# A selective scan in tiles of 4 states by 32 channels instead of 1 state by 128 channels

### What is the reference?

```python
xz = x @ in_W.T
xi, z = jnp.split(xz, 2, axis=-1)
xc = silu(causal_depthwise_conv4(xi) + conv_b)
x_dbl = xc @ xproj_W.T
dt = softplus(x_dbl[..., :16] @ dt_W.T + dt_b)
Bm, Cm = x_dbl[..., 16:32], x_dbl[..., 32:48]
A = -exp(A_log)
# for each time t:
dA = exp(dt_t[..., None] * A)                       # (batch, 512, 16)
h = dA * h + (dt_t * x_t)[..., None] * B_t[:, None, :]
y = einsum('bdn,bn->bd', h, C_t)
# after the scan
y = (y + xc * D) * silu(z)
y = y @ out_W.T
```

### Which lines change?

A step is now 4 states by 32 channels: partition 32k + r holds channel r of a group of 32 channels and the k-th of four states. The 64 steps remain: 4 tiles, 4 values of q, 4 groups of 32 channels c. `dt` and `dt * x` are written to DRAM and come back with each group of 32 channels copied four times (`dt_s`, `dtx_s`); B and C come as 4 rows of 32 partitions each. Each B tile serves four steps: TensorE copies it into PSUM (`b_ps`), VectorE makes `u` for steps 0 and 1 of each four into PSUM, and GpSimd makes `u` for steps 2 and 3 in SBUF, one instruction for both. The sums use a 128 x 32 weight (`fold`: four 32 x 32 identities), and the four steps of a group write the four partition groups of `y`, which has one buffer where it had two.

```diff
-dtx_ps = [bank("dtx_ps0"), bank("dtx_ps1")]
-u = [bank("u0"), bank("u1")]
-y = [bank("y0"), bank("y1")]
+b_ps = [bank("b_ps0"), bank("b_ps1")]
+u_vec = bank("u_vec")
+da_pool = [bank("da_pool0"), bank("da_pool1")]
+y = bank("y")
...
+def load_spread(win, i, off):
+    sp.wait_ge(s_kept[i], win.at(s_kept[i], 32, off - 1))
+    used, which = (i - 2, off) if i >= 2 else (i + 2, off - 1)
+    sp.wait_ge(s_scan, win.at(s_scan, NST * (used + 1), which))
+    e = win.d if off == 0 else win.nd
+    for dst, src, loaded in ((dt_s, a["dt_d"], s_dt_s), (dtx_s, a["dtx_d"], s_dtx_s)):
+        v = src[e, i].rearrange("r c t -> r (c t)")
+        sp.dma_start(dst[:, i % 2, :, :].rearrange("p c t -> p (c t)"),
+                     v.unsqueeze(0).broadcast_to([4, SUB, 4 * T])).then_inc(loaded[i % 2], 16)
...
+# GpSimd: u of steps 2 and 3 of group g, made after p of group g - 2
+def times_b(win, g, off):
+    ...
+    nc.gpsimd.tensor_tensor(u_pool[:, at:at + 2, :], dtx_s[:, i % 2, 2:4, :],
+                            b_rows[:, e, q:q + 1, :].broadcast_to([P, 2, T]), ALU.mult).then_inc(s_u, 1)
...
 # VectorE: u of steps 0 and 1 of each four
-nc.vector.tensor_tensor(u[s % 2][:, :], dtx_ps[i % 2][:, :], b_rows[:, n, :], ALU.mult).then_inc(s_u, 1)
+dve.wait_ge(s_scan, win.at(s_scan, VEC_STEPS[k - 1] + 1, 0 if k else -1))
+nc.vector.tensor_tensor(u_vec[:, :], b_ps[s // 4 % 2][:, :], dtx_s[:, i % 2, s % 4, :],
+                        ALU.mult).then_inc(s_u_vec, 1)
...
 for s in range(STEPS):
-    if s == 0:
+    if not by_pool(s):
         times_b(win, s)
-    if s + 1 < STEPS:
-        times_b(win, s + 1)
     scan(win, s)
...
+# TensorE
+def b_to_psum(win, g, off):
+    ...
+    nc.tensor.matmul(b_ps[g % 2][:, :], ident[:, :], b_rows[:, e, g % 4, :],
+                     start=True, stop=True).then_inc(s_b_ps, 1)
...
-for n in range(2):
-    mm = nc.tensor.matmul(y[i % 2][:, :], ident[:, :], p[:, 2 * (j % SUMS) + n, :],
-                          start=False, stop=(m == MS - 1 and n == 1))
+for c in range(4):
+    mm = nc.tensor.matmul(y[SUB * c:SUB * (c + 1), :], fold[:, :], p[:, 4 * (g % P_GROUPS) + c, :],
+                          start=False, stop=(q == 3))
```

More of the change, by code:

```diff
@@ L31, with by_pool @@
 RING = 8
-SUMS = 2
-DA_RING = 6
+P_GROUPS = 2
+U_RING = 2
+DA_VEC, DA_POOL = 3, 2
+SUB = P // 4
+def by_pool(s):
+    return s % 4 >= 2
+VEC_STEPS = [s for s in range(STEPS) if not by_pool(s)]
+POOL_STEPS = [s for s in range(STEPS) if by_pool(s)]
+VEC_K = {s: k for k, s in enumerate(VEC_STEPS)}
+POOL_K = {s: k for k, s in enumerate(POOL_STEPS)}
 def table(*entries):
@@ L54 @@
-GATE_SLOTS = {3: 3, 19: 0, 35: 1, 51: 2}
+    (5, "X0"), (8, "V0"), (10, "X1"), (13, "V1"), (15, "X2"), (18, "V2"), (20, "X3"), (23, "V3"), (24, "SX"),
+    (27, "XP"), (30, "L0"), (30, "L1"), (30, "L2"), (30, "L3"), (41, "Z0"), (42, "Z1"), (43, "Z2"), (44, "Z3"),
+    (46, "SZ"))
+DVE_SLOTS = table((31, "dx0"), (33, "dx1"), (35, "dx2"), (37, "dx3"))
+GATE_SLOTS = {5: 3, 21: 0, 37: 1, 53: 2}
 GATE_AT = {3: 1, 0: 2, 1: 3, 2: 4}
 POOL_SLOTS = table(
-    (1, "hs0"), (5, "hl2"), (13, "hs1"), (17, "hl3"), (21, "hs2"), (25, "hs3"), (51, "hl0"), (51, "hl1"))
@@ L59 @@
[L59 to L66, removed]
@@ L67 @@
-MOE_POOL = table((3, "a1"), (5, "a2"), (9, "e1"), (9, "r1"), (21, "p1"), (25, "p2"), (60, "e2"), (60, "r2"))
-OWN = ("dt2", "dt3", "L2", "L3", "Q1", "Q2", "Q3", "dx1", "dx2", "dx3")
+    (3, "hs0"), (8, "hl2"), (8, "hs1"), (13, "hl3"), (13, "hs2"), (18, "hs3"), (51, "hl0"), (51, "hl1"))
+MOE_PE = table((17, "tr"), (19, "lg"), *[(s, f"up{g}") for g, s in enumerate((21, 24, 27, 30, 32))], (34, "ct"),
+               *[(s, f"cb{g}") for g, s in enumerate((44, 46, 48, 50))], *[(53 + k, f"dn{k}") for k in range(5)])
@@ new lines @@
+MOE_ACT = table((22, "xt"), (26, "h0"), (26, "h1"), (29, "h2"), (29, "h3"), (30, "sp"), (32, "h4"), (32, "h5"),
+                (35, "h6"), (35, "h7"), (37, "h8"), (39, "ct"), (46, "SH"))
+MOE_DVE = table((9, "b0"), (9, "b1"), (9, "v0"), (9, "v1"), (13, "n0"), (13, "n1"), (21, "lg"), (22, "q1"),
+                (22, "q2"), (23, "q3"), (24, "q4"), (25, "q5"), (26, "q6"), (28, "q7"),
+                *[(s, f"m{g}") for g, s in enumerate((46, 48, 50, 52))], (60, "s2"),
+                (60, "b2"), (60, "b3"), (61, "v2"), (61, "v3"), (63, "n2"), (63, "n3"))
@@ L73, in places @@
+MOE_POOL = table((3, "a1"), (5, "a2"), (9, "e1"), (9, "r1"), (31, "p1"), (33, "p2"), (61, "e2"), (61, "r2"))
 def places(slots):
     names = [name for s in sorted(slots) for name in slots[s]]
-    late = [name for name in names if name in OWN]
-    soon = [name for name in names if name not in OWN]
-    return {name: k + 1 for part in (late, soon) for k, name in enumerate(part)}
+    return {name: k + 1 for k, name in enumerate(names)}
 PE_AT, ACT_AT, DVE_AT, POOL_AT = (places(x) for x in (PE_SLOTS, ACT_SLOTS, DVE_SLOTS, POOL_SLOTS))
@@ L124, in build @@
         dt = sb("dt", [P, NT, T])
[L125 to L129, removed]
+        b_rows = sb("b_rows", [P, 2, 4, T])
+        c_rows = sb("c_rows", [P, 4, T])
+        spread = sb("spread", [P, 2, 2, 4, T])
+        dt_s, dtx_s = spread[:, 0, :, :, :], spread[:, 1, :, :, :]
+        da_vec = sb("da_vec", [P, DA_VEC, T])
+        u_pool = sb("u_pool", [P, 2 * U_RING, T])
         h = sb("h", [P, RING, T])
-        p = sb("p", [P, 2 * SUMS, T])
+        p = sb("p", [P, 4 * P_GROUPS, T])
         state = sb("state", [P, 2, STEPS])
@@ L193, in build @@
         s_pe, s_act, s_dve, s_pool = sem("s_pe"), sem("s_act"), sem("s_dve"), sem("s_pool")
-        s_pe_own, s_act_own, s_dve_own = sem("s_pe_own"), sem("s_act_own"), sem("s_dve_own")
         s_xload, s_fw, s_crow = sem("s_xload"), sem("s_fw"), sem("s_crow")
-        s_b = [sem(f"s_b{k}") for k in range(4)]
-        s_c = [sem(f"s_c{k}") for k in range(4)]
+        s_b, s_b_ps = sem("s_b"), sem("s_b_ps")
+        s_c = [sem(f"s_c{q}") for q in range(4)]
+        s_kept = [sem(f"s_kept{i}") for i in range(NT)]
+        s_dt_s = [sem("s_dt_s0"), sem("s_dt_s1")]
+        s_dtx_s = [sem("s_dtx_s0"), sem("s_dtx_s1")]
         s_w1, s_w2l = sem("s_w1"), sem("s_w2l")
@@ L202, in build @@
         s_set_pe, s_set_act, s_set_dve, s_set_pool = (sem(f"s_set_{e}") for e in ("pe", "act", "dve", "pool"))
[L204 to L210, removed]
+        PER = {id(s_exp): STEPS, id(s_u_vec): len(VEC_STEPS), id(s_u): GROUPS, id(s_scan): STEPS, id(s_mul): PAIRS,
+               id(s_sum): GROUPS, id(s_b_ps): GROUPS, id(s_keep): GROUPS, id(s_gate): NT, id(s_proj): NT,
+               id(s_staged): NT, id(s_pe): len(PE_AT), id(s_act): len(ACT_AT), id(s_dve): len(DVE_AT),
+               id(s_pool): len(POOL_AT), id(s_xload): 16, id(s_fw): 16, id(s_crow): 16, id(s_b): 16,
+               id(s_store[0]): 32, id(s_store[1]): 32, id(s_w1): 16, id(s_w2l): 16}
+        PER.update({id(x): 16 for x in s_c})
+        PER.update({id(x): 32 for x in (*s_kept, *s_dt_s, *s_dtx_s)})
         for x in (set0, set1):
@@ L293, in _ @@
                 sp.sem_inc(q, 64)
-            for q in (*s_b, *s_c, s_xload, s_fw, s_crow):
+            for q in (s_b, *s_c, s_xload, s_fw, s_crow):
                 sp.sem_inc(q, 16)
+            for q in s_kept:
+                sp.sem_inc(q, 32)
+            for q in (*s_dt_s, *s_dtx_s):
+                sp.sem_inc(q, 64)
             for q in (s_w1, s_w2l):
@@ L305, in put_rows, with load_b @@
                 sp.dma_start(a["bc"][win.nd], rows[0:2 * NST, :]).then_inc(s_crow, 16)
[L307 to L318, removed]
+            def load_b(win):
+                sp.wait_ge(s_crow, win.at(s_crow, 16))
+                sp.wait_ge(s_scan, win.at(s_scan, STEPS, -1))
+                src = a["bc"][win.nd, 0:NST, :].rearrange("(k q) t -> k (q t)", k=4)
+                sp.dma_start(b_rows[:, win.nd, :, :].rearrange("p q t -> p (q t)"),
+                             src.unsqueeze(1).broadcast_to([4, SUB, 4 * T])).then_inc(s_b, 16)
@@ new lines, in load_c, with keep_dt @@
+            def load_c(win, q):
+                sp.wait_ge(s_crow, win.at(s_crow, 16))
+                sp.wait_ge(s_mul, win.at(s_mul, PAIRS - 8 + 2 * q + 2))
+                src = a["bc"][win.nd, NST + q:2 * NST:4, :]
+                sp.dma_start(c_rows[:, q, :], src.unsqueeze(1).broadcast_to([4, SUB, T])).then_inc(s_c[q], 16)
+            def keep_dt(win, i):
+                sp.wait_ge(s_act, win.at(s_act, ACT_AT[f"L{i}"]))
+                sp.dma_start(a["dt_d"][win.nd, i].rearrange("r c t -> c r t"), dt[:, i, :]).then_inc(s_kept[i], 16)
@@ L331, in _ @@
             put_rows(w0)
+            load_b(w0)
+            for i in range(NT):
+                keep_dt(w0, i)
+            for i in range(NT):
+                keep_dtx(w0, i)
+                if i == 0:
+                    load_spread(w0, 0, 1)
+            for q in range(4):
+                load_c(w0, q)
             load_front(w0)
             sp.wait_ge(s_set_pe, 2 * NT)
-            for g in range(4):
-                load_bc(w0, g)
```

(134 more changed lines are left out.)

126 lines of the change are left out of this document (58 added, 68 removed), and 6 rows, old and new, of tables (ACT_SLOTS, PE_SLOTS).

### What did one profiled run look like?

How to read it: one execution, slowest core, us unless ns; L and a number is a source line. 1 busy time by engine, 2 the same in 40 slices (tenths; PEclk the granted TensorE clock), 3 DMA queues, 4 the chain that set the end, 5 groups by cost and what they waited for, 6 DMA issues and landing times.

```text
span 5134.7 us, 40898 instructions
## 1 busy us (share of the span) xinstructions
PE 4496.1 (88%) x11530; PEld 2188.3 (43%) x11530; DVE 4406.6 (86%) x5224; ACT 2516.7 (49%) x4119; POOL 2716.9 (53%) x1546
## 2 busy tenths in 40 slices
PE   6888888888999999999998999999899999987667
PEld 3333333334444444444444444444444444443455
DVE  3999999999999999999999999999998999999212
ACT  3555555555454555545455554445555444554121
POOL 1555555555555555555555555555555555555121
PEclk9999999999999999999999999999999999999777
DMA  3222222122223321222332122232222223321100
GB/s 131 91 91 89 90 90 82 72 83 86 97 108 118 117 100 73 93 97 108 117 116 93 73 101 97 108 117 116 89 87 90 97 108 117 117 89 40 53 17 21
DMA packets 110921, 472.12 MB, mean 92 GB/s; under 512 B 11467, under 2 KB 61653, under 8 KB 67174
## 3 DMA queue, kind: packets, MB, share of 16 engines
q1 hardware_dynamic: 110694, 469.52, 24.0%
HBM read 441.69 MB, written 27.79 MB: 91 GB/s over the span
## 4 chain that ended last, share of the span: by engine, by line
PE 55%; DVE 19%; issue 11%; ACT 9%; POOL 5%; DMA 1%; SPq 0%; DVEq 0%; POOLq 0%; ACTq 0%
PE y L968 19%; DVE h L774 15%; PE fb L877 8%; PE fb L868 6%; PE mb L955 5%; POOL p L629 4%; PE mb L925 3%; ACT da L520 3%; PE mb L892 2%; DVE u L762 2%; PE y L965 2%; PE fb L856 2%; PE fb L861 2%; PE mb L939 1%; ACT L453 1%
## 5 line engine op out<-in xcount | busy, mean ns | idle before, releaser
L629 POOL TENSOR_TENSOR p<-h,c_rows 128x1024 f32<-128x1024 f32 x1024 | 2409.9, 2356 | 1997.5 <-DVE h L774 1253.6
L774 DVE TENSOR_TENSOR_SCAN h<-da,state,u 128x512 f32<-128x512 f32 x2048 | 2599.8, 1270 | 83.3 <-ACT da L520 81.3
L968 PE MATMUL y<-p,ident 128*128 128x512 f32 x4104 | 2120.1, 645 | 354.8 <-POOL p L629 354.1
L762 DVE TENSOR_TENSOR u<-dtx_ps,b_rows 128x512 f32<-128x512 f32 x2048 | 1422.1, 696 | 64.6 <-DMA b_rows<-bc 4.8
L520 ACT ACTIVATE da<-dt,a_neg 128x512 f32<-128x512 f32 x2048 | 1382.1, 713 | 83.5 <-DVE h L774 82.0
L968 PEld LDWEIGHTS y<-p,ident 128*128 128x128 f32 x4104 | 801.0, 203 | 1355.8 <-issue 792.0
L484 ACT ACTIVATE state<-h,carry 128x4 f32<-128x4 f32 x512 | 152.3, 297 | 1097.4 <-DVE h L774 1097.3
L877 PE MATMUL fb<-x_t,fw 128*128 128x512 f32 x1024 | 520.1, 633 | 46.2 <-ACT zs L469 23.0
L868 PE MATMUL fb<-xi,fw 128*128 128x512 f32 x1024 | 460.9, 592 | 5.6 <-ACT xi L462 5.6
L877 PEld LDWEIGHTS fb<-x_t,fw 128*128 128x128 f32 x1024 | 210.9, 209 | 344.2 <-issue 284.6
L868 PEld LDWEIGHTS fb<-xi,fw 128*128 128x128 f32 x1024 | 193.8, 190 | 253.2 <-issue 242.9
(11 more groups left out here) (124 smaller groups left out, 2925.3 us busy)
## 6 DMA issues: line engine op xcount, KB each, us to landing
b_rows<-bc SPq DMA_DIRECT2D x128, 1024.0 KB, 4.7
c_rows<-bc SPq DMA_DIRECT2D x128, 1024.0 KB, 4.8
fw<-in_fw SPq DMA_DIRECT2D x33, 2048.0 KB, 8.6
wbuf<-in_w SPq DMA_DIRECT2D x49, 1152.0 KB, 7.2
x_t<-in_x_t SPq DMA_DIRECT2D x33, 512.0 KB, 3.8
part_b<-stage SPq DMA_DIRECT2D x68, 128.0 KB, 1.7
part_f<-stage SPq DMA_DIRECT2D x64, 128.0 KB, 1.7
large<-part_f SPq DMA_DIRECT2D x28, 256.0 KB, 5.0
```

The costliest lines, as they stand in the source:

```text
L629: nc.gpsimd.tensor_tensor(p[:, to:to + 2, :], h[:, at:at + 2, :], c_rows[:, n:n + 2, :], ALU.mult).then_inc(s_mul, 1)
L762: nc.vector.tensor_tensor(u[s % 2][:, :], dtx_ps[i % 2][:, :], b_rows[:, n, :], ALU.mult).then_inc(s_u, 1)
L774: nc.vector.tensor_tensor_scan(h[:, s % RING, :], da[:, at, :], u[s % 2][:, :], state[:, win.d, s:s + 1], ALU.mult, ALU.add).then_inc(s_sc ...
L968: mm = nc.tensor.matmul(y[i % 2][:, :], ident[:, :], p[:, 2 * (j % SUMS) + n, :], start=False, stop=(m == MS - 1 and n == 1))
```

### What were the times without the change?

| | |
|---|---|
| median of 3 runs | 5138.0 us |
| the profiled execution's own time, its span | 5136.5 us, 5134.7 us |
| busy TensorE | 4496.1 us, 88% |
| busy VectorE | 4406.6 us, 86% |
| busy GpSimd | 2716.9 us, 53% |
| busy ScalarE | 2516.7 us, 49% |
| scans on VectorE (L774) | 2048, 2599.8 us |
| `u` on VectorE (L762) | 2048, 1422.1 us |
| `p` on GpSimd (L629) | 1024, 2409.9 us |
| sums into `y` on TensorE (L968) | 4104 matmul records, 2120.1 us |
| DMA | 472 MB, 24% of its engines' span |
| chain that ended last | PE 55%, DVE 19%, issue 11%, ACT 9%, POOL 5% |

### What was expected?

VectorE and TensorE together were taken to bound the 64-step window, with GpSimd tightest after the change; 5138 - 32 x (146 - 132) gave 4690 us, 4480 to 5060 in 8 of 10 cases, faster 0.79.

### Did it help?

The edit cost 21.7% of the run time.

The kernel after takes 6249.4 us (median of 4 runs, 6236.3 to 6273.4) against 5138.2 us: the ratio is 1.2166, with a 95% interval of 1.2128 to 1.2204. It is 1111 us slower.

The account below looks back on a forecast made before the run.

Parts of the forecast that it names:

- VectorE sheds half of its `u`, 22 us a window, and falls to about 115: VectorE, per window with experts: half of the `u` removed, 32 x 0.695 = 22 us, from 135 busy to about 115.
- GpSimd rises to about 122 us a window: GpSimd, per window with experts: 16 more instructions of 2.356 us add 38 us to 84, making it the tightest engine.
- TensorE between 113 and 155 us, about 120 to 130, with partial overlap of the column groups: TensorE, per window: 137 before, 18 us of matmuls added, sums 58 us in series or 14 fully side by side.
- the strongest way named to the slower side: Rival: column groups run one after another, TensorE needs 155 us or more a window, about 5460 us; slower overall 0.18.
- TensorE's lower bound: TensorE's 113 us a window, if the four column groups of the sums run fully side by side.
- loop waits: GpSimd-VectorE loop, one buffer of `y` and B through TensorE add waits; window taken as 132 us, GpSimd's work about 122.
- the 132 taken: Forecast average length of a window in us, for all 32 windows, against 146 before.
- at 92%: GpSimd's forecast busy share of the 132 us window, as VectorE and TensorE had before the change.

### Why was the prediction wrong?

**The main cause: the new transfers use 4 of the 16 DMA engines.** The change brings `dt` and `dt*x` back from DRAM with each row block copied four times, and writes the copies as an outermost dimension of 4. In stretches with only these loads the profile shows a DMA share of 0.26 and 70 to 72 GB/s, where the broadcasts before ran at 0.66 to 0.77 and 278 to 314 GB/s. 2 MB a tile at 72 GB/s are, by estimate, some 29 us, four times a window; later issues on the one queue take 6 to 9 us instead of 0.5, and in a window with experts GpSimd stands about 26 us for the experts' inputs behind them. VectorE also waits 393.7 us over the run until `dt` has been written out. With the same bytes cut into four transfers of 32 partitions each, and nothing else changed, the time fell from 6249.4 to 5221.0 us: 1028 of the 1111 us lost. Cutting the loads of `dt` and `dt*x` alone gave 5375.4 us, cutting all others alone 5948.2.

Two later kernels are used below: the wide one, with every new transfer cut in four, and the wide one with pairs, in which ScalarE also does the four softpluses of a window two and two instead of four in a row (5129.3 us).

Point by point:

- *VectorE sheds half of its `u`, 22 us a window, and falls to about 115: right for the line, not everywhere for the engine.* The line fell from 1422.1 to 705.4 us, 22.4 a window at 32 windows. In windows without experts VectorE fell by just that, from 127 to 105 us (the wide one with pairs, rows below). In those with experts it fell only from 139 to 122: there the experts' `tensor_scalar` took 41 us of VectorE in four windows instead of 9.
- *GpSimd rises to about 122 us a window: right.* It was busy 124.5 of 190 us after, and 121 us a window with experts in the wide one with pairs.
- *TensorE between 113 and 155 us, about 120 to 130, with partial overlap of the column groups: right.* In the wide one with pairs it was busy 124 us in a window with experts, against 138 before. The overlap was nearer to full: eight records took 1.07 us instead of 3.60, a factor of 3.4; a lower granted clock (0.87 against 0.93 in those windows) took part of it back. The 2.38 times that the Trainium skill ("TensorE: Matmul & The Clock Gate", Measured speedup vs the span model) gives for three groups fit this. In series, which was the strongest way named to the slower side, the groups did not run; the time got worse for a reason that was not among the rivals.
- *Two sums, off by a little.* 135 less 22 is 113, not 115, and TensorE's lower bound is 137 + 18 - 58 + 14 = 111, not 113. The forecast uses neither.
- *The step that failed first: that loop waits would add about 10 us a window to GpSimd's 122, and nothing else be added.* The sum had no term for the transfers. The profile before gave the rate of a broadcast, the diff the bytes and the shape; the outermost 4 stood in the diff. The measured window with experts is 186 us instead of the 132 taken.
- *The step that failed second: that the engine with most work, GpSimd, would then run at 92% and set the window.* The wide kernel with pairs takes 5129.3 us, 0.2% under the kernel before, and all engines are at 79% or less. The two kinds of window part here. From one start to the next, those without experts (the first eight; 2 to 8 are averaged) fell from 134.6 to 128.2 us, under the 132 taken for all; those with experts (9 to 31), three quarters of all, did not fall, 151.9 against 150.2.

Busy time in four windows of each kind (length, TensorE, its weight loads, VectorE, ScalarE, GpSimd, granted clock, DMA share, GB/s), first of that kernel, then of the kernel before:

```profile
492.80:1004.80 512.00, 395.69 (x1170) 131.38 (x1169) 419.81 (x426) 280.72 (x444) 451.67 (x225) 0.85 0.50 124
2507.30:3107.40 600.10, 494.50 (x1592) 214.17 (x1592) 488.86 (x526) 307.36 (x496) 483.38 (x256) 0.87 0.49 129
```

```profile
491.80:1030.90 539.10, 452.19 (x1009) 188.13 (x1008) 509.27 (x553) 285.94 (x460) 309.34 (x160) 0.95 0.23 87
2368.30:2969.10 600.80, 553.10 (x1433) 269.35 (x1432) 554.09 (x654) 311.88 (x512) 339.56 (x192) 0.93 0.26 101
```

With experts no engine is busy more than 83% of the window. Without them GpSimd is at 88%, but does not set the window there either: with its 512 `u` instructions cut to 8 of 512 times, 1074 us less busy over the run, such a window still takes 128.2 us, and the whole kernel 5078.0. With the sums and the copies of B cut to 32 of 512 times on TensorE the kernel takes 5078.5. Each removal gave 51 us. The profile's balance says where the gain went: over the whole run VectorE is busy 3850.9 us of a 5131.2 us span instead of 4406.6 of 5134.7, 556 us less, and idle 1280 instead of 728, 552 us more.

These are the waits that took it over, in the groups of the wide kernel with pairs (count, busy, mean ns, idle before):

```profile
L862 DVE TENSOR_TENSOR_SCAN h<-da_vec,state,u_vec 128x512 f32<-128x512 f32 x1024 | 1310.3, 1280 | 126.8 <-ACT da_vec L581 3.8 <-DVE u_vec L842 1.9 <-ACT da_pool L581 0.5
L862 DVE TENSOR_TENSOR_SCAN h<-da_pool,state,u_pool 128x512 f32<-128x512 f32 x1024 | 1268.7, 1265 | 176.8 <-ACT da_pool L581 176.6
L842 DVE TENSOR_TENSOR u_vec<-b_ps,spread 128x512 f32<-128x512 f32 x1024 | 705.4, 689 | 226.2 <-PE b_ps L1050 198.5 <-issue 15.3
L792 DVE TENSOR_SCALAR large<-large,small 128x256 f32<-128x256 f32 x112 | 233.5, 2124 | 45.6 <-POOL small L669 45.5
L760 DVE TENSOR_TENSOR dt<-fb,dt 128x512 f32<-128x512 f32 x128 | 86.3, 674 | 199.3 <-PE fb L942 199.3
```

Before, VectorE waited 83.3 us ahead of all its scans and 64.6 ahead of `u`. Now B comes through TensorE (198.5 us), `x` for `dt*x` comes through TensorE's one bank `fb` (199.3, of which 62.8 are one wait ahead of the first window, where the kernel before has one of 56.2), and exponentials come from a shorter ring (176.6). A scan of `da_vec` directly follows the `u` that it needs, and has 126.8 us before it, about 0.12 each, that go to no other engine. In each of these places the change gave up buffers or lead, or put a step through another engine between: the ring of exponentials has 3 and 2 places instead of 6, `u` on VectorE one bank instead of two. That this is the reason is argued, not shown. Which chain sets the window with experts stays open: relieving one end moved the waits to another, three times.

### What carries over to other kernels?

When a change moves an operand from a broadcast load to a new transfer, cost the transfer by its shape as well as its bytes: read the DMA share and GB/s of a stretch with only such a load, and keep the partitions outermost (an outermost 4 ran at a share of 0.26, pieces of 32 partitions at 0.90). One slow load on an in-order queue is paid by whoever waits for the loads behind it, here the experts' inputs, so the line that waits need not be the line that is wrong. Time each kind of window by itself: an average hid that the gain came in one kind and not in the other. And VectorE, busy for 86% of the span, was relieved of 13% of its work for 0.2% of the time; the same edit had shortened the rings and added a hop through another engine, so count buffers and steps of lead before and after.

### What did the runs show of the hardware?

- Four fp32 matmuls on 32-column groups run side by side: 1.07 us for eight records instead of 3.60 for eight of 128 columns.
- The time that a DMA's issue takes on the queue is not a constant. For two 256 KB loads it was 0.46 and 0.50 us in the kernel before, and 5.85 and 9.36 for the same loads behind four-engine transfers.
- VectorE's `tensor_scalar` from SBUF to SBUF, 128 x 256, took 552 ns on average before and 2124 after, 176 us in all, and 989 with GpSimd's `u` cut short. The Trainium skill ("SBUF — State Buffer", Who interferes with whom) names `tensor_scalar` among the operations that can enter a mode which contends with GpSimd for a shared port, where whoever comes first has it for the whole instruction. The three means agree with that, and in four windows with experts of the wide kernel with pairs the median was 2.43 us, close to the 2.36 of one of GpSimd's large instructions.
- TensorE's mean granted clock was 0.919 before, with TensorE busy for 88% of the span; 0.847 at 79%, in the wide kernel with pairs; 0.792 at 68%, after the change; and 0.759 at 70%, in the wide kernel with pairs and most of the sums and copies of B taken away. With wide transfers alone one dt matmul, without a long pause ahead, took 1.12 us at a granted clock of 1.00 (2.4 GHz); the next, after a pause of 2.37 us, took 2.07 us at 0.50 (1.2 GHz). So part of what less work on TensorE saves comes back as matmuls at half clock: the sums and copies taken away were 900 us, and TensorE was busy only 537 us less.
